# A three-stage vision tower kernel: the middle stage's PSUM rotation widened from 22 to 24 places, and steps of VectorE, ScalarE and SyncE put in another order

## Chip, cores, metric

The kernel runs on one core of a Trainium2 chip, as one program. The metric is the device time of one execution in microseconds. All arithmetic is float32.

## The reference

The input is 64 images, cut into 64 patches each: 4096 tokens. In short:

```python
h = tok(x)                          # layernorm over 768 pixels, product to 256, layernorm
h = h + attn(layernorm(h))          # 16 heads of 16, softmax over the 64 patches of an image
h = h + ffn(layernorm(h))           # layernorm, 256 -> 1024, silu, -> 256, weights stored as integers with scales
h = h + mix(layernorm(h))           # u = silu(..), v = silu(..), Toeplitz mixing of v over patches, (u * y) @ o_w
h = h + moe(layernorm(h))           # router: 4 of 16 experts a token, gated, plus a shared expert for every token
```

In `moe` each token goes to the four best experts out of the two best groups of four; each expert is `silu(x @ gate) * (x @ up) @ down` with 256 hidden features, and the results are added with the router's weights. The shared expert has 512 hidden features.

## The kernel before

The kernel is written out by hand per engine: each engine has its own instruction stream, and semaphores carry every dependence. `pipeline(eng, turns, per, stages, peel)` gives the order: for each step s it calls each entry `(fn, lag)` of its list, in order, for item s - lag. So the lists are the order of work, and a larger lag puts a call one or more whole steps later. When the items run out, the steps go on with only those entries that have an item left (the drain).

There are three stages. The **first** (tokens, attention) takes 32 tiles of 128 tokens. TensorE's list per step is scores (lag 3), patches_out (0), o_turn (4), queries_keys (2), project (4), p_turn (3), values (2), a_turn (1), heads_out (3); in the profile these are lines 1484, 1440, 1516, 1460, 1523, 1496, 1471, 1448 and 1507. ScalarE's list (L933) has `exponentials` (L911), `o_turned` (L923, copies the turned attention output out of PSUM for the projection), `qk_read` (`qT` L887, `kT` L894), `p_turned` (L916), `v_read` (L905), `a_turned` (L877) and `store_h1`. The product `values` writes the bank that `kT` was read from.

The **middle** stage (feed-forward, mixing, router, shared expert) takes 16 items of two tiles. TensorE's list is B_STEPS: fc1, xxT, gu, o, count, down, v, u, fc2, n2T, xmT, mix, router. `gu` and `down` are the shared expert's two products, seven and eight steps behind. An item's results go to `out` in DRAM (`store_h3`), come back into `sh_y` (`load_back`, L642, two DMAs), VectorE adds the shared expert's output (`shared_out`, L1229; `shared_hidden`, L1223, makes the hidden values from what ScalarE, L982, took through silu), and `store_shared` (L622, two DMAs) writes the sum. `choose` and `place` rank the experts and count rows; GpSimd scatters the tokens into `rows_dram`, one region per expert (L843).

PSUM has eight banks. `Turns` lays the uses of a step out as a row of places (22 in all, of which fc1 and gu take 4 each, v, u and mix 2 each) and gives place p bank p mod 8. `Turns.free` makes TensorE wait, before it writes a place, until the last use of the same bank has been read; it goes back eight places at a time and passes over places whose item doesn't exist.

After the last item's `place`, VectorE computes where each expert's rows start and which rows each tile takes (`slot_tables`, L1328 to L1353, once) and which expert each of 143 tiles has (`slot_experts`, L1368 to L1375, once). SyncE writes 128 rows of padding behind each of the 16 experts' rows (`end_regions`, L651 and L652: it loads a row number and issues a DMA, 16 times), and loads the first eight tiles of rows (`first_rows`, L655 and L656).

SyncE's order of the middle stage is one list:

```python
pipeline(sp, B_TURNS, B_PER, [(load_h1, 0), (load_experts, 0), (store_shared, SHARED_LAG + 2), (load_back, SHARED_LAG + 1), (store_h3, 4),
                              (load_down, 4), (end_regions, 5), (first_rows, 6)], peel=3)
```

with SHARED_LAG = 7. `load_back` waits until the item's `store_h3` and the `store_shared` of two items before have landed; `store_shared` waits for `shared_out`.

The **expert** stage runs 143 tiles of 128 rows: turn (L1687), gate/up (L1679), down (L1696), and GpSimd adds the rows into `out` (L865). TensorE enters it when all of `gu` and `down` have been read.

Of the kernel before, what the change touches and what calls it, by code (L numbers as in the profile page):

```python
# [11 lines left out]
P = 128  # L12
# [121 lines left out]
class Turns:  # L134
# [15 lines left out]
    def free(self, pe, g, stage, off):  # L150
# [5 lines left out]
        while True:  # L156
# [5 lines left out]
            other, there = self.uses[k]  # L162
            n = self.per[other]
# [14 lines left out]
def build(nc, io, debug=()):  # L178

    with ExitStack() as ctx:  # L180
# [9 lines left out]
        def dram(name, shape, dt=F32):  # L190
# [235 lines left out]
                   ("n2T", 0), ("xmT", 3), ("mix", 2), ("router", 3)]  # L426
        b_banks = Turns([(stage, (j - lag) * PRODUCTS[stage] + c) for j in range(B_PER) for stage, lag in B_STEPS
                         for c in range(PRODUCTS[stage])],
                        {stage: n * B_PER for stage, n in PRODUCTS.items()}, B_TURNS, b_read, 0, 8, peel=2)
# [15 lines left out]
        def item(g, j):  # L445
            return g * B_PER + j
# [52 lines left out]
        def _(sp):  # L499
# [145 lines left out]
            def end_regions(g, j):  # L645

                if isinstance(g, int) and item(g, j) == ITEMS - 1:
                    sp.wait_ge(zeros_stored, 48)
                    sp.wait_ge(ends_known, 1)
                    for n in range(EXPERTS):  # L650
                        end = sp.value_load(end_rows[0:1, n:n + 1], min_val=0, max_val=EXPERTS * REGION - P)  # L651
                        sp.dma_start(rows_dram[bass.ds(end, P), :], pad_rows[:]).then_inc(pads_in, 16)  # L652
# [5 lines left out]
            def first_rows(g, j):  # L658

                if isinstance(g, int) and item(g, j) == ITEMS - 1:  # L660
# [6 lines left out]
                    for t in range(XG):  # L667
                        load_rows(t)

            pipeline(sp, B_TURNS, B_PER, [(load_h1, 0), (load_experts, 0), (store_shared, SHARED_LAG + 2), (load_back, SHARED_LAG + 1), (store_h3, 4),  # L670
                                          (load_down, 4), (end_regions, 5), (first_rows, 6)], peel=3)
# [202 lines left out]
        def _(act):  # L874
# [58 lines left out]
            pipeline(act, GROUPS, G, [(store_h1, 5), (exponentials, 3), (o_turned, 4), (qk_read, 2), (p_turned, 3),  # L933
# [87 lines left out]
        def _(dve):  # L1021
# [273 lines left out]
            def place(g, j):  # L1295
# [17 lines left out]
                at_least(dve, rows_made, item(g, j) * 3 + 3)  # L1313

            cn = [0]

            def slot_tables(g, j):
# [10 lines left out]
                dve.tensor_copy(end_rows[:], next_row[:]).then_inc(ends_known, 1)  # L1328
# [26 lines left out]
            def slot_experts(g, j):  # L1355
# [25 lines left out]
                (slot_tables, 4), (shared_out, SHARED_LAG + 1),  # L1381
                (norm_h1, 0), (norm_h3, 3), (v_bias, 2), (h2_made, 1), (gated, 2), (slot_experts, 5)], peel=2)
# [36 lines left out]
        def _(pe):  # L1419
# [238 lines left out]
            for name, lag in B_STEPS:  # L1658
                b_steps.append((b_stage[name], lag))
# [98 lines left out]
```

## Time and profile before

| | us |
|---|---|
| median of 3 runs | 1445.15 (1444.08 to 1451.47) |
| the profiled execution | 1445.07 |
| its span in the profile | 1443.3 |
| TensorE busy | 1366.6 (95% of the span) |
| VectorE / ScalarE / GpSimd busy | 765.6 / 632.5 / 677.1 |

The profile gives the start and duration of every instruction, by line of the kernel, and for idle time in front of one the instruction that released it. In an order of time, instructions of one line that follow each other are merged into one row: start, time from its first start to its last end, engine, line, what it writes and reads, how many, and in brackets the idle time before it. PE is TensorE, DVE VectorE, ACT ScalarE, SPq SyncE's DMA queue. Tensor names are those of the underlying memory, so several tiles share one (`work`, `expert_d`, `expert_gu`).

### The profile page before, as it was taken

How to read it: one execution, taken by the hardware profiler on the slowest of the kernel's cores; microseconds unless marked ns; L12 is line 12 of the kernel's file. 1: busy time of each engine (PE TensorE's matmuls, PEld its weight loads, DVE VectorE, ACT ScalarE, POOL GpSimd, SP SyncE). 2: the span in 40 equal slices, each digit the busy share in tenths (PEclk: the TensorE clock that was granted, in tenths of full speed). 3: DMA queues.
4: the chain of work that ended last, by engine and by line, in shares of the span. 5: the costliest groups of instructions: out<-in, count | busy, mean ns of one | idle time of the engine just before them, and what ended most of it. 6: DMA issues, size and time to landing. Idle time of an engine off the chain costs nothing. (4 is left out here: it accounts for less than half of the span.)

```text
span 1443.3 us, 32728 instructions
## 1 busy us (share of the span) xinstructions
PE 1366.6 (95%) x11002; PEld 1195.1 (83%) x11002; DVE 765.6 (53%) x2184; ACT 632.5 (44%) x1311; POOL 677.1 (47%) x898
## 2 busy tenths in 40 slices
PE   7999999994999999999999999888999999999997
PEld 6888888883787888888888888767899999998996
DVE  6778777752246776555555554573233333333332
ACT  1664665562333333333333223311456556565563
POOL 5445444431433765444444454630265555555555
PEclk9999999996999999999999999999999999999999
DMA  8842222302400111111111111254265555555554
GB/s 317 279 129 83 99 98 94 113 15 99 175 16 15 69 61 55 63 58 55 55 55 59 63 55 56 88 190 157 54 112 96 102 95 101 97 99 92 98 100 65
DMA packets 93952, 136.55 MB, mean 95 GB/s; under 512 B 15361, under 2 KB 79489, under 8 KB 93057
## 3 DMA queue, kind: packets, MB, share of 16 engines
q1 hardware_dynamic: 62480, 93.12, 19.9%
q0 software_dynamic: 26736, 37.64, 14.6%
q10 hardware_dynamic: 4608, 4.20, 0.9%
q8 instruction: 68, 1.11, 0.3%
q14 instruction: 60, 0.48, 0.1%
HBM read 77.75 MB, written 57.16 MB: 93 GB/s over the span
## 5 line engine op out<-in xcount | busy, mean ns | idle before, releaser
L865 POOL DMA_INDIRECT out<-o_w,work x143 | 222.3, 1555 | 237.9 <-issue 171.8
L1679 PE MATMUL ps<-fc_w 128*128 128x128 f32 x2288 | 278.9, 275 | 0.3 <-ACT fc_w L998 0.3
L1679 PEld LDWEIGHTS ps<-fc_w 128*128 128x128 f32 x2288 | 266.8, 192 | 0.5 <-ACT fc_w L998 0.5
L1404 DVE TENSOR_TENSOR uv_w<-uv_w,ps 128x256 f32<-128x256 f32 x143 | 60.3, 421 | 256.9 <-ACT uv_w L1016 256.9
L1008 ACT ACTIVATE fc_w<-expert_gu 128x1024 f32 x143 | 151.2, 1057 | 38.7 <-issue 38.7
L843 POOL DMA_INDIRECT rows_dram<-work,to_rows x128 | 127.8, 999 | 51.2 <-issue 51.2
L1696 PE MATMUL ps<-expert_d,uv_w 128*128 x572 | 147.2, 380 | 0.2 <-DVE uv_w L1404 0.2
L1561 PE MATMUL ps<-work,sh_gu 128*128 128x256 f32 x512 | 120.3, 396 | 9.0 <-DVE work L1229 8.8
L776 POOL TENSOR_TENSOR b_var<-b_mv,eps_col 128x2 f32<-128x2 f32 x48 | 9.7, 202 | 246.2 <-DVE b_mv L1152 245.9
L1561 PEld LDWEIGHTS ps<-work,sh_gu 128*128 128x128 f32 x512 | 100.8, 199 | 24.6 <-issue 10.2
L1561 PE MATMUL ps<-expert_d,fc_w 128*128 128x256 f32 x512 | 116.4, 386 | 2.3 <-ACT expert_d L948 2.3
L1554 PE MATMUL ps<-fc_w,expert_d 128*128 128x256 f32 x512 | 113.2, 379 | 0.9 <-ACT expert_d L959 0.9
L1016 ACT ACTIVATE uv_w<-ps 128x256 f32<-128x256 f32 x143 | 54.9, 384 | 128.7 <-PE ps L1679 128.6
L1561 PEld LDWEIGHTS ps<-expert_d,fc_w 128*128 128x128 f32 x512 | 97.4, 193 | 16.0 <-ACT expert_d L948 3.1
L1554 PEld LDWEIGHTS ps<-fc_w,expert_d 128*128 128x128 f32 x512 | 97.2, 190 | 14.5 <-ACT expert_d L959 1.3
L1696 PEld LDWEIGHTS ps<-expert_d,uv_w 128*128 128x128 f32 x572 | 97.8, 191 | 7.9 <-issue 0.5
L966 ACT ACTIVATE expert_d<-expert_d 128x512 f32<-128x512 f32 x32 | 19.7, 630 | 178.7 <-DVE expert_d L1191 178.7
L738 POOL TENSOR_TENSOR ve<-mv,eps_col 128x1 f32<-128x1 f32 x96 | 20.3, 212 | 157.0 <-DVE mv L1056 157.0
L1440 PE MATMUL ps<-expert_gu 128*128 128x256 f32 x384 | 92.6, 392 | 0.0
L911 ACT ACTIVATE work<-work 128x1024 f32<-128x1024 f32 x32 | 33.8, 1057 | 112.7 <-DVE work L1106 112.7
L1440 PEld LDWEIGHTS ps<-expert_gu 128*128 128x128 f32 x384 | 71.7, 193 | 13.8 <-issue 5.0
L1174 DVE SCALAR_TENSOR_TENSOR work<-ps,work 128x512 f32<-128x512 f32 x16 | 11.1, 692 | 127.7 <-PE ps L1554 127.7
(208 smaller groups left out, 2563.2 us busy)
## 6 DMA issues: line engine op xcount, KB each, us to landing
work<-rows_dram SPq DMA_DIRECT2D x143, 144.0 KB, 2.5
expert_gu<-in_x SPq DMA_DIRECT2D x32, 384.0 KB, 3.7
expert_gu<-in_xT SPq DMA_DIRECT2D x32, 384.0 KB, 3.1
out<-work SPq DMA_DIRECT2D x64, 128.0 KB, 2.4
h_dram<-work ACTq DMA_DIRECT2D x32, 128.0 KB, 1.7
work<-h_dram SPq DMA_DIRECT2D x32, 128.0 KB, 2.8
work<-out SPq DMA_DIRECT2D x32, 128.0 KB, 2.7
expert_d<-in_expert_d SPq DMA_DIRECT2D x1, 4096.0 KB, 16.7
```

The lines of the kernel that those rows point to most:

```text
L738: pool.tensor_tensor(ve[:, which, j4:j4 + 1], mv[:, which, j4, 1:2], eps_col[:], ALU.add).then_inc(ve_done[which], 1)
L843: pool.indirect_dma_start(rows_dram, bass.IndirectOffsetOnAxis(ap=to_rows[:, j % 2, t, k:k + 1], axis=0), xm[:, j % 2, t, :], None).then_i ...
L865: pool.indirect_dma_start(out, bass.IndirectOffsetOnAxis(ap=xg[:, j % XG, ID:ID + 1].bitcast(I32), axis=0), y[:, j % G, :], None, compute_ ...
L911: act.activation(e[:, j % G], e[:, j % G], ACT.Exp, scale=HD ** -0.5).then_inc(e_done, 1)
L1008: act.activation(w_now[:, j % 2].rearrange("p k n -> p (k n)"), expert_gu[:, bass.ds(e_of, 1), :, :].rearrange("p e k n -> p (e k n)"), AC ...
L1016: act.activation(act_g[:, j % G, :], ps[:, b, 0:FE], ACT.Silu).then_inc(act_g_done, 1)
L1404: dve.tensor_tensor(hT[:, j % G].rearrange("p k t -> p (k t)"), act_g[:, j % G, :], ps[:, b, FE:2 * FE], ALU.mult).then_inc(d_read["gu"], 1)
L1440: ins = pe.matmul(ps[:, b, 0:DIM], xT_in[:, j % G, k, :], tok_wc[:, k, :], start=(k == 0), stop=(k == KX - 1))
L1554: ins = pe.matmul(ps[:, b, col:col + width], left(k), right(k), start=(k == 0), stop=(k == chunks - 1))
L1561: ins = pe.matmul(ps[:, b, half * H * P:(half + 1) * H * P], w[:, k, col:col + P], src[:, k, :], start=(k == 0), stop=(k == KD - 1))
L1679: ins = pe.matmul(ps[:, b, c * P:(c + 1) * P], w_now[:, j % 2, k, c * P:(c + 1) * P], xgT[:, j % G, k, :], start=(k == 0), stop=(k == KD - 1))
L1696: ins = pe.matmul(ps[:, b, 0:DIM], hT[:, j % G, k, :], expert_d[:, bass.ds(e_of, 1), k, :].rearrange("p e n -> p (e n)"), start=(k == 0), ...
```

## The change

Four edits. (1) B_STEPS gets two places that nothing uses, so a step has 24 places, a multiple of the eight banks; `Turns.free` passes over them. (2) VectorE's `slot_tables` and `slot_experts` come one step later each (lags 5 and 6), and the copy of the end rows that SyncE's pads need moves out of `slot_tables` into `place`. (3) On ScalarE, first stage, `o_turned` stands in front of `exponentials`. (4) On SyncE the reload stands in front of the store of the item before, the pad rows come in two parts of eight in two steps, and the first eight row loads as three and five, in steps 7 and 8 behind, in front of the stores of their step.

```diff
@@ Turns.free
             other, there = self.uses[k]
+            if other not in self.read:
+                continue
             n = self.per[other]
@@
         B_STEPS = [("fc1", 1), ("xxT", 2), ("gu", SHARED_LAG), ("o", 3), ("count", 4), ("down", SHARED_LAG + 1),
                    ("v", 2), ("u", 2), ("fc2", 1),
-                   ("n2T", 0), ("xmT", 3), ("mix", 2), ("router", 3)]
-        b_banks = Turns([(stage, (j - lag) * PRODUCTS[stage] + c) for j in range(B_PER) for stage, lag in B_STEPS
-                         for c in range(PRODUCTS[stage])],
-                        {stage: n * B_PER for stage, n in PRODUCTS.items()}, B_TURNS, b_read, 0, 8, peel=2)
+                   ("n2T", 0), ("xmT", 3), ("unused", 0), ("mix", 2), ("router", 3), ("unused2", 0)]
+        uses_of = {"unused": 1, "unused2": 1, **PRODUCTS}
+        b_banks = Turns([(stage, (j - lag) * uses_of[stage] + c) for j in range(B_PER) for stage, lag in B_STEPS
+                         for c in range(uses_of[stage])],
+                        {stage: n * B_PER for stage, n in uses_of.items()}, B_TURNS, b_read, 0, 8, peel=2)
@@ SyncE
-            def end_regions(g, j):
-
-                if isinstance(g, int) and item(g, j) == ITEMS - 1:
-                    sp.wait_ge(zeros_stored, 48)
-                    sp.wait_ge(ends_known, 1)
-                    for n in range(EXPERTS):
-                        end = sp.value_load(end_rows[0:1, n:n + 1], min_val=0, max_val=EXPERTS * REGION - P)
-                        sp.dma_start(rows_dram[bass.ds(end, P), :], pad_rows[:]).then_inc(pads_in, 16)
+            def end_regions(part):
+
+                def step(g, j):
+                    if isinstance(g, int) and item(g, j) == ITEMS - 1:
+                        sp.wait_ge(zeros_stored, 48)
+                        sp.wait_ge(ends_known, 1)
+                        for n in range(part * EXPERTS // 2, (part + 1) * EXPERTS // 2):
+                            end = sp.value_load(end_rows[0:1, n:n + 1], min_val=0, max_val=EXPERTS * REGION - P)
+                            sp.dma_start(rows_dram[bass.ds(end, P), :], pad_rows[:]).then_inc(pads_in, 16)
+                return step
...
-                    for t in range(XG):
+                    for t in range(3):
                         load_rows(t)
 
-            pipeline(sp, B_TURNS, B_PER, [(load_h1, 0), (load_experts, 0), (store_shared, SHARED_LAG + 2), (load_back, SHARED_LAG + 1), (store_h3, 4),
-                                          (load_down, 4), (end_regions, 5), (first_rows, 6)], peel=3)
+            def more_rows(g, j):
+
+                if isinstance(g, int) and item(g, j) == ITEMS - 1:
+                    for t in range(3, XG):
+                        load_rows(t)
+
+            pipeline(sp, B_TURNS, B_PER, [(load_h1, 0), (load_experts, 0), (load_back, SHARED_LAG + 1), (first_rows, 7), (more_rows, 8),
+                                          (store_shared, SHARED_LAG + 2), (store_h3, 4),
+                                          (load_down, 4), (end_regions(0), 5), (end_regions(1), 6)], peel=3)
@@ ScalarE, first stage
-            pipeline(act, GROUPS, G, [(store_h1, 5), (exponentials, 3), (o_turned, 4), (qk_read, 2), (p_turned, 3),
+            pipeline(act, GROUPS, G, [(store_h1, 5), (o_turned, 4), (exponentials, 3), (qk_read, 2), (p_turned, 3),
                                       (v_read, 2), (a_turned, 1)], peel=2)
@@ VectorE, place
                 at_least(dve, rows_made, item(g, j) * 3 + 3)
+                if isinstance(g, int) and item(g, j) == ITEMS - 1:
+                    dve.tensor_copy(end_rows[:], next_row[:]).then_inc(ends_known, 1)
@@ VectorE, slot_tables
-                dve.tensor_copy(end_rows[:], next_row[:]).then_inc(ends_known, 1)
@@ VectorE's list
-                (slot_tables, 4), (shared_out, SHARED_LAG + 1),
-                (norm_h1, 0), (norm_h3, 3), (v_bias, 2), (h2_made, 1), (gated, 2), (slot_experts, 5)], peel=2)
+                (slot_tables, 5), (shared_out, SHARED_LAG + 1),
+                (norm_h1, 0), (norm_h3, 3), (v_bias, 2), (h2_made, 1), (gated, 2), (slot_experts, 6)], peel=2)
@@ TensorE
             for name, lag in B_STEPS:
-                b_steps.append((b_stage[name], lag))
+                if name in b_stage:
+                    b_steps.append((b_stage[name], lag))
```

## Rows read from the trace of the kernel before

**Rows 1.** Busy us of each engine by stretch, then granted clock, DMA share, GB/s.

```profile
27.00:337.00 310.00, 297.22 (x3883) 258.03 (x3883) 225.37 (x456) 181.24 (x443) 130.59 (x242) 1.00 0.34 115
...
440.00:905.00 465.00, 459.09 (x2910) 383.67 (x2908) 275.06 (x822) 151.57 (x327) 235.47 (x346) 1.00 0.17 56
...
968.00:1018.00 50.00, 38.62 (x160) 32.47 (x160) 17.07 (x41) 5.67 (x13) 7.22 (x8) 0.93 0.51 164
```

**Rows 2.** Order of time on TensorE, end of the middle stage (sh_gu is gu, sh_d down).

```profile
936.64 7.14 PE L1561 MATMUL ps<-work,sh_gu 128*128 128x256 f32 x32 [0.17 <-DVE expert_d L1200]
...
963.98 3.70 PE L1554 MATMUL ps<-sh_d,a_rows 128*128 128x256 f32 x16
971.95 8.83 PE L1561 MATMUL ps<-work,sh_gu 128*128 128x256 f32 x32 [4.27 <-DVE work L1229]
...
999.38 8.83 PE L1561 MATMUL ps<-work,sh_gu 128*128 128x256 f32 x32 [3.67 <-DVE work L1229]
...
1011.50 3.62 PE L1554 MATMUL ps<-sh_d,a_rows 128*128 128x256 f32 x16
1018.09 0.63 PE L1687 MATMUL ps<-ident,work 128*128 128x128 f32 x4 [2.98 <-issue]
```

**Rows 3.** Order of time on VectorE in the same stretch.

```profile
935.81 1.28 DVE L1200 TENSOR_TENSOR expert_d<-expert_d,ps 128x512 f32<-128x512 f32 x2 [4.60 <-PE ps L1604]
...
966.77 0.17 DVE L1328 CAST end_rows<-next_row 128x16 int32<-128x16 f32 x1
...
971.11 0.69 DVE L1229 TENSOR_TENSOR work<-ps,work 128x512 f32<-128x512 f32 x1
...
984.88 2.53 DVE L1368 TENSOR_TENSOR work<-ends_b,tile_no 128x2288 f32<-128x2288 f32 x1
...
991.18 0.74 DVE L1223 TENSOR_TENSOR work<-work,ps 128x256 f32<-128x256 f32 x2
...
1017.30 0.69 DVE L1229 TENSOR_TENSOR work<-ps,work 128x512 f32<-128x512 f32 x1 [4.91 <-DMA work<-out]
```

**Rows 4.** Order of time on SyncE's queue: pads, first rows, the last reload.

```profile
976.79 16.74 SPq L652 DMA_DIRECT2D rows_dram<-pad_rows  x16
...
997.32 8.49 SPq L656 DMA_DIRECT2D work<-rows_dram  x8
...
1013.81 1.29 SPq L642 DMA_DIRECT2D work<-out  x2
```

**Rows 5.** A steady step: VectorE's read of fc2, TensorE's next fc1.

```profile
865.01 0.69 DVE L1174 SCALAR_TENSOR_TENSOR work<-ps,work 128x512 f32<-128x512 f32 x1 [8.96 <-PE ps L1554]
...
867.98 4.35 PE L1561 MATMUL ps<-expert_d,fc_w 128*128 128x256 f32 x19
```

**Rows 6.** Order of time on ScalarE, first stage: an early tile's kT, then a steady tile.

```profile
29.24 1.51 ACT L894 ACTIVATE expert_d<-ps,kb_par,head_parity 128x128 f32<-128x128 f32 x4 [0.18 <-PE ps L1460]
...
259.22 1.06 ACT L911 ACTIVATE work<-work 128x1024 f32<-128x1024 f32 x1 [3.43 <-DVE work L1106]
260.18 0.61 ACT L923 ACTIVATE work<-ps,qkv_b 128x128 f32<-128x128 f32 x2
260.68 0.63 ACT L887 ACTIVATE expert_gu<-ps,qkv_b 128x128 f32<-128x128 f32 x2
261.42 1.51 ACT L894 ACTIVATE expert_d<-ps,kb_par,head_parity 128x128 f32<-128x128 f32 x4
```

**Rows 7.** Order of time on TensorE, same tiles: v, the output transposes, v.

```profile
30.80 1.09 PE L1471 MATMUL ps<-work,expert_gu 128*64 128x128 f32 x16 [1.60 <-ACT expert_d L894]
...
259.22 0.38 PE L1516 MATMUL ps<-ident,expert_d 128*128 128x128 f32 x2
...
263.06 1.09 PE L1471 MATMUL ps<-work,expert_gu 128*64 128x128 f32 x16
```

**Rows 8.** The last tile of the first stage: exponential on ScalarE, p-transposes on TensorE.

```profile
335.06 1.06 ACT L911 ACTIVATE work<-work 128x1024 f32<-128x1024 f32 x1 [3.40 <-DVE work L1106]
...
338.07 1.92 PE L1496 MATMUL ps<-ident,work 128*128 128x128 f32 x8
```

## Prediction

> **What bounds the kernel now.** I read the busy times by stage first. In the first stage (27 to 337 us) TensorE is busy 297 of 310 us, in the steady middle stage (440 to 905) 459 of 465, each at full granted clock; but from 968 to 1018, where the middle stage runs dry before the expert stage begins, it is busy 38.6 of 50 us, at a mean clock of 0.93 [rows 1]. So steady TensorE work sets the time and an edit pays only where TensorE stands. I then went to TensorE's order of time there [rows 2]. In these last steps only the shared expert is left: per item a gate/up product (`gu`, 32 matmuls) and a down product (16). `gu` of item 13 waits 4.27 us and that of item 15 waits 3.67 us, both until `shared_out` (L1229) has run on VectorE, and the first matmul of the expert stage, at 1018.09, comes after another 2.98 us. After the waits of 4.27 and 3.67 us `gu` takes 8.83 us instead of 7.14: the granted clock fell from 2.4 to 1.2 GHz for part of it, 1.7 us each time.
>
> Why L1229 is late stands in two other orders of time. VectorE runs the slot tables from 966.77 to 971.11 and only then `shared_out(11)` [rows 3]. SyncE issues 16 pad rows in 16.74 us from 976.79 and 8 row loads in 8.49 us from 997.32, both in front of the store and reload of later items; its last reload goes out at 1013.81 and VectorE's last L1229 has waited 4.91 us for that DMA when it starts at 1017.30 [rows 3, 4]. The chain there is pads, reload, L1229, `gu`.
>
> **The rotation of 24.** Each PSUM use waits for the read of the use eight places back. With 22 places an item, `gu`'s first bank was last used by the first `mix` bank of the step before; when `mix` has run out, the search goes on to `down`, which is why `gu` waits for L1229. With 24 places the bank of a stage is the same in each step: first `gu` follows second `mix`, and in the drain its own previous product, read about 8 us earlier. The wait for L1229 is gone. The unused places are skipped, so such a bank's follower looks 16 places back.
>
> What it adds: in steady steps the closest new pair is the first `fc1` bank behind `fc2`. VectorE has read `fc2` at 865.01 + 0.69 = 865.70, the next `fc1` starts at 867.98: 2.28 us in hand [rows 5]. Cost 0, covered by two transposes, `mix` and `router`; were the cover gone it could cost at most what L1174 takes, 0.69 us in each of 16 steps, 11 us. One real cost is at 936.64: VectorE's two reads of `mix` run 935.81 to 937.09 [rows 3], `gu` started after the first and must now wait for the second: +0.6 us [rows 2, 3]. At the end, `down(15)` must wait for the read of `down(14)`: +1.1 us, inside the sum below.
>
> **The end of the middle stage, step by step.** `down(11)` lets `gu(13)` go at 967.4 [rows 2], plus the 0.6: 968.0. From there TensorE's chain is `gu` 6.98 (7.14 less the overlap with the next) and `down` 3.45 a step: `gu(14)` starts at 978.5, `gu(15)` at 988.9 and `down(14)` at 995.9.
>
> VectorE: the hidden product of item 13 ends about 1.1 us behind its `gu`, at 976.1; the slot tables (now one step later, 4.35 us from 966.77 to 971.11 [rows 3], less the copy that moves into `place`) end at 980.4, `shared_out(12)` at 981.1, `shared_out(13)` at 989.9. The expert tables took from 984.88 to 991.18, 6.3 us [rows 3]; now they lie in 989.9 to 996.2, and behind them are queued the four hidden products of item 15 (2 us, alternating with ScalarE): 998.2. `down(14)` is free of that; `shared_out(14)` ends at 1000.3, `down(15)` runs 1000.4 to 1004.1, `shared_out(15)` to 1004.9. The expert stage begins at 1005.0.
>
> SyncE must keep up. The end rows are copied at 966.94 as before. Store of item 11 at 969.1 (two DMAs, 1.3 us), eight pads at 1.09 us (16.74 us for 16 [rows 4]) to 979.6, reload of 13 to 981.0, store of 12 to 982.5, eight pads to 991.3, reload of 14 to 992.7, three row loads (about 4 us: 1.06 each from 8.49 for 8, and 0.8 ahead of the first) to 996.6, store of 13. A pair of DMAs is usable 3.5 us after its first issue (1013.81 to 1017.30 [rows 3, 4]), so the store has landed at 1000.2, the reload of 15 goes out then and is there at 1003.7. VectorE needs it at 1004.2: half a microsecond in hand, and the tightest place of the change. The other five row loads follow until 1007; the fourth tile is needed near 1011. Moving the reload in front of the store costs nothing in steady steps: it waits for a store of two items before, and the stores and `store_h3` that stand behind that wait are not due. The reload of item 12 now goes right behind the 4 MB load of the down weights, but it is needed only at 980.4; before, it went out at 973.
>
> Sum of this stretch: 1018.09 - 1005.0 = **-13.1 us**, the 0.6 included and the two slow-clock losses (3.4) among what goes.
>
> **ScalarE's order in the first stage.** Per tile ScalarE did exponential (ready 259.22), `o_turned`, `qT`, then `kT` from 261.42; TensorE's `v` product at 263.06 needs `kT`, which ends at 261.42 + 1.51 = 262.93 [rows 6, 7]. Now `o_turned` is first and cannot begin before the transposes started at 259.22 are there (259.22 + 0.38, about 259.64 [rows 7]), so the exponential waits 0.42 us behind it though its input is ready. Starts follow each other by 0.25 for a 128-column copy and 0.96 behind the exponential (259.22 to 260.18), so `kT` begins at 259.64 + 0.5 + 0.96 + 0.5 = 261.60, 0.18 later. How much is in hand: `v` could follow `kT` by 0.05 us (29.24 + 1.51 = 30.75 to 30.80, a place where it did wait [rows 6, 7]), it follows by 0.13 or less; 0.07 is in hand, so **+0.11 us a tile**. Bounds: 0, and 0.42 if nothing is in hand. 26 of the 32 tiles run like this one: +2.9 us, between 0 and 10.9.
>
> It gives back where the exponential itself is late (two tiles behind the dequantisation, the last two full tiles): the 0.5 us of `o_turned` (260.18 to 260.68) leaves the way from exponential to `kT` [rows 6]: -0.5 each, an estimate, -2.0. In the last step the p-transposes (338.07) waited for `o_turned` and the projection behind the exponential of 335.06 [rows 8]; they can now start at 335.06 + 1.06 + 0.05 = 336.2: -1.9. Nothing hides the end of this stage, as the middle stage loads what it stores. Sum of the first stage -1.0, between -4 and +7.
>
> **Sum.** -13.1 - 1.0 = -14.1. The profiled execution took 1445.07 us (span 1443.3 and 1.8 around it), 0.1 below the median of the runs, so I sum against it: 1431.0 us.
>
> **Rivals.** (1) *SyncE is late.* If the pads or the store of item 13 land 3 us later than I reckoned, for instance because the scatters and the weight load fill the DMA engines, the reload of 15 is what VectorE waits for and the expert stage starts at 1008 to 1009: 1435 us. For it: 0.5 us in hand; against: pads went out evenly at 1.09 us. (2) *ScalarE's shift is paid in full*, 0.42 us a tile: +8 us, 1439 us. For it: `kT` to `v` is the closest meeting of the stage; against: `kT` also waited for its own product, which takes up 0.24 of the shift. (3) *The end stays bound* by pads and row loads, which are not fewer but split: the last two waits (3.67 and 2.98) and one slow `gu` (1.7) remain: +8.3, 1439 us. (4) *Slower: the clock.* The new 0.1 us pause in front of each `v`, at every tile, brings the granted clock down to 1.2 GHz for stretches that cost 1.7 us each, as after the waits near 970 and 999 [rows 2]. Every second tile would be +22 us: 1453 us; from nine stretches on the kernel is slower than before. Against it: from 27 to 337 us the clock is full, with small pauses of the same kind in it [rows 1]. The Trainium skill, "TensorE: Matmul & The Clock Gate", section "A second HAM failure mode: psum-queue depth-cycling", speaks for this rival: it says that frequent tiny idles between groups of matmuls, from cycling through PSUM banks, make the clock go back and forth between its levels. By that rule the middle stage too would show drops, and [rows 1] show none in 465 us.
>
> **Chances.** Forecast 0.68; (1) 0.12; (2) 0.08; (3) 0.08; (4) 0.04. A measurement of this kernel tells about 0.5%, 7.2 us, from no change, so faster means under 1437.9: the forecast and (1), 0.80. (2) and (3) fall within 0.5%: 0.16. Slower: 0.04. The range goes from the first stage without its loss (1427) to (2) and (3) (1439).
>
> **What would show it.** Right: no wait for L1229 in front of `gu`; `gu(13)` follows `down(11)` at once; both `gu(13)` and `gu(15)` at 7.1 us; pads in two groups of eight; the expert stage starts about 14 us earlier; first-stage period up by about 0.1 us a tile and the last proj no longer behind the exponential; `fc1` without waits. Wrong: a wait of more than 1 us for the reload in front of the last L1229 (rival 1), a period longer by 0.3 or more (2), `fc1` waiting for `fc2`, or new stretches at 1.2 GHz (4).

## The result and the profile after

| | before | after |
|---|---|---|
| median, us | 1447.45 (1444.08 to 1451.47, 4 runs) | 1431.32 (1429.96 to 1434.32, 4 runs) |
| ratio, 95% interval | | 0.9891 (0.9874 to 0.9908) |
| the profiled execution | 1445.07 | 1430.14 |
| its span | 1443.3 | 1428.4 |

The kernel became 1.1% faster. The forecast was 1431.0 us, from 1427 to 1439. The sum was made against the profiled execution of before, whose span fell by 14.9 us; -14.1 was forecast. The medians lie 16.1 us apart, as the profiled execution of before was 2.4 us below its median. That forecast and measurement agree so well is partly luck, since one term was missed and another came in from a side that the change does not touch. So I split the span at places that both traces show:

| stretch, on TensorE | before | after | difference |
|---|---|---|---|
| start to scores of tile 0 | 32.19 | 33.67 | +1.48 |
| to scores of tile 31 | 299.55 | 300.09 | +0.54 |
| to the first matmul of the middle stage | 26.86 | 23.11 | -3.75 |
| to `gu(11)` | 578.04 | 578.55 | +0.51 |
| to the first matmul of the expert stage | 81.45 | 67.61 | -13.84 |
| to the end | 425.25 | 425.38 | +0.13 |

The busy times of the page of after, and its table by stretch (busy us of each engine, granted clock, DMA share, GB/s), to hold against [rows 1]:

```profile
PE 1363.9 (95%) x11002; PEld 1192.3 (83%) x11002; DVE 765.8 (54%) x2184; ACT 630.2 (44%) x1311; POOL 676.6 (47%) x898
```

```profile
27.00:337.00 310.00, 301.31 (x3890) 259.32 (x3888) 226.14 (x459) 178.06 (x442) 130.86 (x243) 1.00 0.35 115
...
440.00:905.00 465.00, 458.46 (x2909) 383.10 (x2908) 274.99 (x824) 152.44 (x326) 234.35 (x348) 1.00 0.18 56
...
968.00:1004.00 36.00, 33.93 (x158) 29.11 (x156) 17.33 (x45) 6.00 (x14) 6.50 (x7) 1.00 0.54 179
```

The last row is the change: from 968 us until the expert stage starts, TensorE is busy 33.9 of 36 us at full clock, where it was 38.6 of 50 at 0.93. TensorE's order of time there (start, duration, idle time before it), which answers to [rows 2]:

```profile
935.42 7.14 PE L1574 MATMUL ps<-work,sh_gu 128*128 128x256 f32 x32 [0.76 <-DVE expert_d L1212]
...
953.98 8.57 PE L1574 MATMUL ps<-work,sh_gu 128*128 128x256 f32 x32
...
966.29 7.07 PE L1574 MATMUL ps<-work,sh_gu 128*128 128x256 f32 x32
...
987.01 7.07 PE L1574 MATMUL ps<-work,sh_gu 128*128 128x256 f32 x32
993.91 3.62 PE L1567 MATMUL ps<-sh_d,work 128*128 128x256 f32 x16
998.40 3.69 PE L1567 MATMUL ps<-sh_d,a_rows 128*128 128x256 f32 x16 [0.88 <-DVE work L1241]
1003.03 0.63 PE L1701 MATMUL ps<-ident,work 128*128 128x128 f32 x4 [0.94 <-issue]
```

No `gu` waits for `shared_out` (now L1241), and the two products of 8.83 us, `gu(13)` and `gu(15)`, take 7.07. `gu(12)`, at 953.98, stays slow: 8.57 us, and 8.84 before, in both kernels behind waits of 1.48 and 0.75 us that the change does not touch. Of the 13.84 us of this stretch 10.0 are waits (4.27, 0.87, 3.67 and 2.98 us before, 0.88 and 0.94 after) and 3.5 are the two products, so the clock alone is a quarter of the gain. One wait each is left in front of `down(15)` and of the expert stage. Who ends the last one stands in VectorE's and SyncE's orders of time, which answer to [rows 3] and [rows 4]:

```profile
987.21 0.69 DVE L1241 TENSOR_TENSOR work<-ps,work 128x512 f32<-128x512 f32 x1 [2.62 <-PE ps L1567]
...
1002.24 0.69 DVE L1241 TENSOR_TENSOR work<-ps,work 128x512 f32<-128x512 f32 x1 [3.98 <-DMA work<-out]
```

```profile
969.97 8.16 SPq L656 DMA_DIRECT2D rows_dram<-pad_rows  x8
978.24 1.35 SPq L645 DMA_DIRECT2D work<-out  x2
...
981.98 8.17 SPq L656 DMA_DIRECT2D rows_dram<-pad_rows  x8
...
992.93 2.61 SPq L661 DMA_DIRECT2D work<-rows_dram  x3
995.58 1.32 SPq L625 DMA_DIRECT2D out<-work  x2
998.74 1.29 SPq L645 DMA_DIRECT2D work<-out  x2
```

The last `shared_out` starts at 1002.24. `down(15)` ended at 998.40 + 3.69 = 1002.09, and the reload issued at 998.74 is put down as what came last: 3.50 us from issue to use, as before. The product and the reload end together. Nothing is in hand there, and other traces of this order show the reload later still, as told below.

In the first stage, TensorE in a steady tile and at the end of the stage ([rows 7, 8] of before):

```profile
263.56 1.03 PE L1536 MATMUL ps<-work 128*128 128x256 f32 x4
264.42 1.04 PE L1509 MATMUL ps<-ident,work 128*128 128x128 f32 x8
265.51 1.09 PE L1484 MATMUL ps<-work,expert_gu 128*64 128x128 f32 x16
...
335.80 1.13 PE L1536 MATMUL ps<-work 128*128 128x256 f32 x4 [0.72 <-ACT work L935]
338.18 1.09 PE L1509 MATMUL ps<-ident,work 128*128 128x128 f32 x8 [1.25 <-ACT work L923]
340.01 1.13 PE L1520 MATMUL ps<-expert_d 128*64 128x34 f32 x32 [0.74 <-ACT expert_d L928]
```

and ScalarE in the same steady tile ([rows 6] of before):

```profile
261.97 0.63 ACT L935 ACTIVATE work<-ps,qkv_b 128x128 f32<-128x128 f32 x2 [3.85 <-PE ps L1529]
262.49 1.06 ACT L923 ACTIVATE work<-work 128x1024 f32<-128x1024 f32 x1
...
263.93 1.53 ACT L906 ACTIVATE expert_d<-ps,kb_par,head_parity 128x128 f32<-128x128 f32 x4
```

`kT` (L906) ends at 265.46, `v` (L1484) starts at 265.51; the transposes in front of it also end at 265.46, and matmuls that follow without a wait start a little before the modelled end of the last one (264.42 against 263.56 + 1.03 = 264.59). So `v` starts late by about a tenth of a microsecond. The period from scores to scores is 9.73 us, and was 9.60.

### The profile page after: what moved, and what is told of

Same layout as the page of the kernel before. It is cut to its first block, busy times and chain, and to the rows that moved or that the text cites. A ratio compares the mean times of both kernels' runs of the same rounds, so it can differ in the third digit from the quotient of the medians.

```text
span 1428.4 us, 32729 instructions
## 1 busy us (share of the span) xinstructions
PE 1363.9 (95%) x11002; PEld 1192.3 (83%) x11002; DVE 765.8 (54%) x2184; ACT 630.2 (44%) x1311; POOL 676.6 (47%) x898
## 4 chain that ended last, share of the span: by engine, by line
PE 51%; POOL 13%; issue 11%; DMA 8%; ACT 8%; DVE 5%; POOLq 3%; SPq 2%; ACTq 0%; DVEq 0%
PE ps L1567 17%; PE ps L1574 16%; POOL out L877 10%; DMA out<-o_w,work 7%; PE ps L1453 6%; ACT expert_d L906 3%; PE ps L1484 2%; PE ps L1520 2%; POOLq L873 2%; PE ps L1693 1%; PE ps L1497 1%; ACT work L923 1%; ACT expert_gu L899 1%; PE ps L1560 1%; ACT expert_d L960 1%
## 5 line engine op out<-in xcount | busy, mean ns | idle before, releaser
L1574 PE MATMUL ps<-work,sh_gu 128*128 128x256 f32 x512 | 116.4, 386 | 0.8 <-DVE expert_d L1212 0.8
L971 ACT ACTIVATE expert_d<-ps,fc_b 128x256 f32<-128x256 f32 x128 | 53.7, 471 | 51.5 <-PE ps L1574 51.4
## 6 DMA issues: line engine op xcount, KB each, us to landing
expert_d<-in_expert_d SPq DMA_DIRECT2D x1, 4096.0 KB, 16.1
```

The lines of the kernel that those rows point to most:

```text
L971: ins = act.activation(hidT[:, 2 * c + k, :], ps[:, b_bank("fc1", j, c), k * H * P:(k + 1) * H * P], ACT.Silu, bias=fc1_b[:, 2 * c + k:2 * ...
L1574: ins = pe.matmul(ps[:, b, half * H * P:(half + 1) * H * P], w[:, k, col:col + P], src[:, k, :], start=(k == 0), stop=(k == KD - 1))
```

## The experiments

My theory was that of the forecast: the three waits in front of `gu` and the expert stage go because the rotation unties `gu` from `shared_out` and, separately, because SyncE and VectorE deliver earlier; the first stage gives a microsecond. The rivals were that one of the two alone does it, that the clock does it, and that SyncE's chain still sets the end. I compare stretches of the trace beside the times, since the start of the program (to the scores of tile 0) varied between 32.1 and 34.9 us among kernels with the same start.

### Each part alone

**ScalarE's order alone**, everything else as before:

```diff
-            pipeline(act, GROUPS, G, [(store_h1, 5), (exponentials, 3), (o_turned, 4), (qk_read, 2), (p_turned, 3),
+            pipeline(act, GROUPS, G, [(store_h1, 5), (o_turned, 4), (exponentials, 3), (qk_read, 2), (p_turned, 3),
```

> The kernel before with only ScalarE's new order in the first stage. My theory (the shift is mostly absorbed, and late exponentials give back): steady period 9.72 us a tile instead of 9.60, the two tiles behind the dequantisation at 10.3 and 10.4 instead of 11.0 and 11.2, the last two at 8.8 and 8.4 instead of 9.3 and 8.9, and the p-transposes of the last tile 4.4 us behind its scores instead of 6.3. Sum +3.3 - 1.4 - 1.0 - 1.9 = -1.0: 0.999 of the time before, 'same'. Rival (the shift is paid in full): 10.0 us a tile and +8 us. Rival (the order is what brought the kernel its 16 us): -10 us or more. The end of the middle stage should look as before: waits of 4.3, 0.9, 3.7 and 3.0 us.

**The rotation alone** (and the lines that pass over the unused places):

```diff
-                   ("n2T", 0), ("xmT", 3), ("mix", 2), ("router", 3)]
+                   ("n2T", 0), ("xmT", 3), ("unused", 0), ("mix", 2), ("router", 3), ("unused2", 0)]
```

> The kernel before with only the rotation of 24 places. My theory (the rotation alone only moves the wait, because the reloads still stand behind 16 pads and 8 row loads on SyncE): gu(13) follows down(11) without a wait and gu(15) too, but down(15) then waits for the read of down(14), and that for its reload issued near 1007, so the expert stage starts 79 to 81 us after gu(11) instead of 81.5: -1 us in all, 'same'. Rival (TensorE's waits for VectorE were the whole cost): the expert stage starts about 70 us after gu(11), -11 us.

**SyncE's and VectorE's orders alone**, with 22 places and ScalarE as before:

```diff
-                (slot_tables, 4), (shared_out, SHARED_LAG + 1),
+                (slot_tables, 5), (shared_out, SHARED_LAG + 1),
...
-            pipeline(sp, B_TURNS, B_PER, [(load_h1, 0), (load_experts, 0), (store_shared, SHARED_LAG + 2), (load_back, SHARED_LAG + 1), (store_h3, 4),
-                                          (load_down, 4), (end_regions, 5), (first_rows, 6)], peel=3)
+            pipeline(sp, B_TURNS, B_PER, [(load_h1, 0), (load_experts, 0), (load_back, SHARED_LAG + 1), (first_rows, 7), (more_rows, 8),
+                                          (store_shared, SHARED_LAG + 2), (store_h3, 4),
+                                          (load_down, 4), (end_regions(0), 5), (end_regions(1), 6)], peel=3)
```

> The changed kernel with the old rotation of 22 places and ScalarE's old order: only the orders of VectorE and SyncE are new. My theory: gu still waits for the sum of the step before, about 1 us for gu(13), 2.8 us for gu(14) (whose sum now has the slot tables in front) and 1 us for gu(15), and one gu may run partly at the lower clock; the reloads are in time. Expert stage 71 to 73 us after gu(11) instead of 81.5: -8 to -10 us. Rival (the orders do nothing without the rotation): -3 us or less.

**Rotation and orders**, all but ScalarE's edit:

```diff
-            pipeline(act, GROUPS, G, [(store_h1, 5), (o_turned, 4), (exponentials, 3), (qk_read, 2), (p_turned, 3),
+            pipeline(act, GROUPS, G, [(store_h1, 5), (exponentials, 3), (o_turned, 4), (qk_read, 2), (p_turned, 3),
```

> The changed kernel with ScalarE's old order, so rotation and orders together. My theory: the end of the middle stage as in the changed kernel, expert stage 67.6 us after gu(11), first stage as before (9.60 us a tile): -13 us, within 2 us of the changed kernel. With the rotation alone at -1 and the orders alone at -9 the two together are worth more than their sum. Rival (they overlap, so that either would do): no better than the better one of the two. Rival (ScalarE's order carries the gain): 1440 us or more.

Measured (the kernel before beside them: 1446.85 us, 1444.09 to 1451.54, 20 runs):

| | median, us | ratio to before, 95% interval | tile period | scores(31) to middle stage | `gu(11)` to expert stage |
|---|---|---|---|---|---|
| before | | | 9.60 | 26.86 | 81.45 |
| ScalarE alone | 1443.95 | 0.9982 (0.9969 to 0.9994) | 9.72 | 23.23 | 80.65 |
| rotation alone | 1446.04 | 0.9997 (0.9985 to 1.0009) | 9.60 | 27.33 | 81.35 |
| orders alone | 1439.08 | 0.9955 (0.9941 to 0.9970) | 9.60 | 26.07 | 73.21 |
| rotation and orders | 1434.41 | 0.9922 (0.9905 to 0.9938) | 9.60 | 26.44 | 68.70 |
| all | 1431.32 | 0.9891 (0.9874 to 0.9908) | 9.73 | 23.11 | 67.61 |

The last row is the first measurement of above, with its own runs of before (1447.45 us) beside it.

In the last stretch the rotation alone is worth 0.1 us, the orders alone 8.2, both together 12.8. The parts don't add. I had expected it so (81.35 us stands beside 79 to 81, 73.2 beside 71 to 73), but both together came 1.1 us later than the 67.6 that I expected, and 3.1 us above the changed kernel instead of within 2. TensorE and SyncE's queue in the kernel with the rotation alone show why:

```profile
971.16 7.07 PE L1564 MATMUL ps<-work,sh_gu 128*128 128x256 f32 x32
...
1002.23 5.38 PE L1557 MATMUL ps<-sh_d,work 128*128 128x256 f32 x16 [3.29 <-DVE work L1232]
1014.49 6.32 PE L1557 MATMUL ps<-sh_d,a_rows 128*128 128x256 f32 x16 [6.88 <-DVE work L1232]
```

```profile
979.63 16.82 SPq L655 DMA_DIRECT2D rows_dram<-pad_rows  x16
...
1010.20 1.30 SPq L645 DMA_DIRECT2D work<-out  x2
```

`gu(13)` waits for nothing any more, but the wait has only moved behind it, to `down(14)` and `down(15)` (3.29 and 6.88 us), since the reload still stands behind sixteen pads. With the orders alone it is the other way round; TensorE, at the end of the middle stage:

```profile
970.16 7.14 PE L1574 MATMUL ps<-work,sh_gu 128*128 128x256 f32 x32 [0.87 <-DVE work L1241]
...
983.41 8.83 PE L1574 MATMUL ps<-work,sh_gu 128*128 128x256 f32 x32 [2.65 <-DVE work L1241]
...
996.57 7.14 PE L1574 MATMUL ps<-work,sh_gu 128*128 128x256 f32 x32 [0.88 <-DVE work L1241]
```

The data is there in time, but every `gu` still waits for `shared_out`, once behind the slot tables (2.65 us, and 1.7 us at the lower clock), otherwise for the turn-round of TensorE to VectorE and back (0.87). So the rival "one of them alone" falls.

ScalarE's edit is worth 1446.85 - 1443.95 = 2.9 us alone (0.9 to 4.5 by the interval; I had expected 1.0), and the stretch behind scores(31) takes 23.1 to 23.9 us in the versions that have it and 26.1 to 27.3 in those without. Its cost in steady tiles is there too, 0.12 us a tile. TensorE in the kernel before, at the end of the first stage:

```profile
336.82 1.46 PE L1523 MATMUL ps<-work 128*128 128x256 f32 x4 [3.75 <-ACT work L923]
338.07 1.92 PE L1496 MATMUL ps<-ident,work 128*128 128x128 f32 x8
340.67 1.93 PE L1507 MATMUL ps<-expert_d 128*64 128x34 f32 x32 [0.69 <-ACT expert_d L916]
```

The projection waits 3.75 us for the exponential and for `o_turned` behind it, and then the products run at 1.2 GHz: the transposes take 1.92 us instead of the 1.09 of after.

### SyncE's chain

**The pads in one block** again, as before, with all else changed:

```diff
-                                          (load_down, 4), (end_regions(0), 5), (end_regions(1), 6)], peel=3)
+                                          (load_down, 4), (end_regions(0), 5)], peel=3)
...
-                        for n in range(part * EXPERTS // 2, (part + 1) * EXPERTS // 2):
+                        for n in range(EXPERTS):
```

> The changed kernel with the 16 pads in one block in the first of the two steps. My theory (SyncE's queue has about half a microsecond in hand, so splitting is worth what the reload of item 13 gains): pads from 970 to 986.5, the reload of 13 goes out at 986.6 instead of 978.2 and is there at 990.1, 2.3 us after VectorE wants it; expert stage 69 to 70 us after gu(11) instead of 67.6 (+1.5 to +2.5). Rival (TensorE alone sets this stretch, SyncE has slack): 67.6, no change. Rival (the split is most of the gain): +8 or more.

**The slot tables a step earlier** again:

```diff
-                (slot_tables, 5), (shared_out, SHARED_LAG + 1),
+                (slot_tables, 4), (shared_out, SHARED_LAG + 1),
```

> The changed kernel with the slot tables one step earlier again, in front of shared_out(11). My theory (gu no longer needs shared_out, so TensorE doesn't see it at once, but the store of item 11 and with it the whole chain on SyncE starts 4.3 us later, and the reload of item 15 is the tight one): no wait in front of gu(13), reload of 15 about 4.3 us later, expert stage 71 to 72 us after gu(11) instead of 67.6. Rival (with the rotation in place the tables' position costs nothing): 67.6. Rival (TensorE still waits for the tables): gu(13) waits 4 us.

**All eight rows in front of the store**:

```diff
-                    for t in range(3):
+                    for t in range(XG):
                         load_rows(t)
...
-                    for t in range(3, XG):
+                    for t in range(0):
                         load_rows(t)
```

> The changed kernel with all eight first row loads in front of the store of item 13, instead of three. My theory (the chain store 13 landed, reload 15, last sum is critical to within about 1 us): five more loads at 1.09 us put the reload of 15 5.4 us later, and the expert stage starts 72 to 73 us after gu(11) instead of 67.6. Rival (SyncE isn't on the path): 67.6 to 68.

Measured: from `gu(11)` to the expert stage 71.97, 70.90 and 74.29 us, against 67.61; one time each, 1435.69, 1436.51 and 1440.3 us. SyncE's queue and TensorE with the pads in one block:

```profile
971.28 17.56 SPq L656 DMA_DIRECT2D rows_dram<-pad_rows  x16
988.94 1.35 SPq L645 DMA_DIRECT2D work<-out  x2
```

```profile
1002.01 5.38 PE L1567 MATMUL ps<-sh_d,a_rows 128*128 128x256 f32 x16 [3.65 <-DVE work L1241]
```

I expected 1.5 to 2.5 us and it was 4.4. The reload of item 13 goes out 9.9 us later than after, counted from `gu(11)`, `shared_out(13)` waits for it and stands in front of the 6 us of expert tables; `down(15)` pays 3.65 us for that, and another 1.7 us at the lower clock (5.38 against 3.69), which I had left out. So here it is the reload of item 13 that sets the end, by way of `down(15)`, and not the last one.

SyncE's queue with the tables early, and TensorE behind it:

```profile
1003.25 1.29 SPq L645 DMA_DIRECT2D work<-out  x2
```

```profile
1007.57 1.09 PE L1701 MATMUL ps<-ident,work 128*128 128x128 f32 x4 [4.22 <-issue]
```

The tables in front of `shared_out(11)` do not stop TensorE, as the rotation has untied `gu`: `gu(13)` starts 30.9 us behind `gu(11)`, as after. They delay the store of item 11 and with it everything in SyncE's queue; the last reload goes out 66.6 us behind `gu(11)` instead of 63.3, and the stretch grows by the same 3.3 (I had expected 4.3; against the second trace of the changed kernel, below, it is 2.3). And with eight rows first, SyncE's queue and VectorE's last sum:

```profile
995.58 8.12 SPq L661 DMA_DIRECT2D work<-rows_dram  x8
...
1006.90 1.29 SPq L645 DMA_DIRECT2D work<-out  x2
```

```profile
1010.45 0.69 DVE L1241 TENSOR_TENSOR work<-ps,work 128x512 f32<-128x512 f32 x1 [10.65 <-DMA work<-out]
```

Five more row loads at 1.1 us each in front of the store are 5.5 us; the other 1.1 of the last reload's 6.6 is that the row loads began later against `gu(11)`, as they do in all traces of this order but the first (below), and the stretch grew by 6.7. Three edits on three sides of the same queue, and each shows at the end, two of them by the last reload. It is the tightest place of the changed kernel, as the forecast had it, and tighter than the forecast had it.

### What is left in the first stage, and a version that is faster

**Two unused places in the first stage's rotation**, so that `v` writes another bank than the one `kT` was read from:

```diff
-        A_STEPS = [("tok", 0, 1), ("oT", 4, 1), ("qk", 2, 2), ("proj", 4, 1), ("pT", 3, 2), ("v", 2, 1), ("anT", 1, 1),
-                   ("pv", 3, 1)]
+        A_STEPS = [("tok", 0, 1), ("oT", 4, 1), ("qk", 2, 2), ("proj", 4, 1), ("pT", 3, 2), ("unused", 0, 1), ("v", 2, 1),
+                   ("anT", 1, 1), ("unused2", 0, 1), ("pv", 3, 1)]
```

> The changed kernel with 12 places instead of 10 in the first stage's rotation over four banks, so that v writes the bank that proj and not kT was read from. My theory (v's wait for kT's read is what the new order of ScalarE costs, 9.73 instead of 9.60 us a tile): 9.60 us a tile again with the late tiles still at 10.3 or less, 3.3 us less in the first stage, 0.998 of the changed kernel's time. Rival (the longer period comes from the exponential being later for the p-transposes): it stays at 9.73.

Measured: 1429.47 us (4 runs), ratio to before 0.9883 (0.9848 to 0.9918). The period is 9.60 us again, and `v` starts before the modelled end of the transposes, where after it started behind it:

```profile
262.33 1.04 PE L1509 MATMUL ps<-ident,work 128*128 128x128 f32 x8
263.30 1.09 PE L1484 MATMUL ps<-work,expert_gu 128*64 128x128 f32 x16
```

That shows that the 0.12 us a tile came from the order of the banks and not from the later exponential, whose place is unchanged: scores(1) to scores(31) is 4.0 us shorter than after. That it was `kT`'s bank is read from `v`'s start; the two places give other products of the stage other banks too. The span of this execution is no shorter (1429.25 against 1428.4): scores(1) came 0.8 us later, the end of the stage took 0.7 more (two of its last products ran partly at 1.2 GHz: 1.69 us for 1.13 and 0.69 for 0.44), and this execution had the reload of item 15 late, as below (68.79 us in the last stretch, and 1.7 more behind it). The gain in the whole time, 0.002 by expectation, is not resolved by these runs.

**Three edits more**: the places above; the middle stage's two unused places in front of `fc2`, so that `gu(11)` does not wait for the second mix bank; and SyncE's store in front of the row loads of its step:

```diff
-                   ("v", 2), ("u", 2), ("fc2", 1),
-                   ("n2T", 0), ("xmT", 3), ("unused", 0), ("mix", 2), ("router", 3), ("unused2", 0)]
+                   ("v", 2), ("u", 2), ("unused", 0), ("unused2", 0), ("fc2", 1),
+                   ("n2T", 0), ("xmT", 3), ("mix", 2), ("router", 3)]
...
-            pipeline(sp, B_TURNS, B_PER, [(load_h1, 0), (load_experts, 0), (load_back, SHARED_LAG + 1), (first_rows, 7), (more_rows, 8),
-                                          (store_shared, SHARED_LAG + 2), (store_h3, 4),
+            pipeline(sp, B_TURNS, B_PER, [(load_h1, 0), (load_experts, 0), (load_back, SHARED_LAG + 1), (store_shared, SHARED_LAG + 2),
+                                          (first_rows, 7), (more_rows, 8), (store_h3, 4),
```

> The changed kernel with three more edits: 12 places in the first stage's rotation, both unused places of the middle stage's rotation in front of fc2 instead of behind xmT and router, and on SyncE the store in front of the first rows. My theory: 9.60 us a tile; no extra 0.6 us in front of gu(11), whose bank then follows the first mix bank; reload of 15 about 1.7 us earlier, so that the last sum waits for TensorE and not for the reload, expert stage 67.5 us after gu(11). Sum -3.3 - 0.6 - 0.5 = -4.4 against the changed kernel, ratio to it 0.997. Rival (the earlier first stage gives the gain back, as the reload and the waits for DMAs set the end anyway): within 0.1% of the changed kernel.

**SyncE's order of that version alone**, and **the changed kernel once more** beside both:

> The changed kernel with only SyncE's store in front of the first rows. My theory (reload of 15 hangs on the landing of store 13, which stands behind three row loads): store 13 goes out 3.9 us earlier, the reload of 15 then goes out right behind the row loads, about 1.7 us earlier than in the changed kernel, and the last shared_out waits for TensorE instead of the DMA. The expert stage 67.4 to 67.6 us after gu(11), at the lower end of what the changed kernel's versions show (67.6 to 68.8). Rival (another wait is as late): 68.5 or more.

> The changed kernel itself, beside the version with three more edits, for a comparison on the same chip, and for a second trace of it. My theory: about 0.989 of the kernel before; first stage 9.73 us a tile and 23 us from the last scores to the middle stage, as a property of the order and not of one execution; expert stage 67.6 to 68.8 us after gu(11), since TensorE and the reload arrive within about 1 us of each other. Rival (the 1.8 us beyond the forecast at the end of the first stage were luck of that execution): 25 us there.

Measured (before beside them: 1447.07 us, 1445.30 to 1449.06, 7 runs):

| | median, us | ratio to before, 95% interval | tile period | `gu(11)` to expert stage | span |
|---|---|---|---|---|---|
| three edits more | 1425.68 | 0.9857 (0.9841 to 0.9874) | 9.60 | 67.52 | 1423.78 |
| SyncE's order alone | 1429.84 (one run) | | 9.73 | 67.50 | 1428.08 |
| the changed kernel again | 1432.51 | 0.9903 (0.9886 to 0.9919) | 9.73 | 68.62 | 1430.38 |

Three edits more make the fastest kernel of the study: 1425.68 / 1432.51 = 0.995 of the changed kernel on the same chip, 6.8 us where I had expected 4.4, and the two intervals against before do not overlap. The three were not run one by one. By the traces, which differ by 6.6 us, 4.0 lie between scores(1) and scores(31) and 1.1 from `gu(11)` to the expert stage; 1.7 lie ahead of scores(1), where the start also varies by itself, 0.6 in the rest of the middle stage and in the expert stage, and 0.8 are given back at the end of the first stage. Its `gu(11)` no longer waits:

```profile
930.73 7.14 PE L1574 MATMUL ps<-work,sh_gu 128*128 128x256 f32 x32
```

The changed kernel run again shows what a late reload costs. SyncE's queue with its order alone, then SyncE's queue and TensorE of the changed kernel in this second execution:

```profile
993.02 1.29 SPq L625 DMA_DIRECT2D out<-work  x2
995.69 2.60 SPq L661 DMA_DIRECT2D work<-rows_dram  x3
998.40 1.34 SPq L645 DMA_DIRECT2D work<-out  x2
```

```profile
994.26 2.61 SPq L661 DMA_DIRECT2D work<-rows_dram  x3
996.92 1.32 SPq L625 DMA_DIRECT2D out<-work  x2
1000.08 1.29 SPq L645 DMA_DIRECT2D work<-out  x2
```

```profile
1004.47 0.63 PE L1701 MATMUL ps<-ident,work 128*128 128x128 f32 x4 [1.94 <-issue]
1005.35 3.56 PE L1693 MATMUL ps<-fc_w 128*128 128x128 f32 x16 [0.26 <-ACT fc_w L1010]
```

With the store first, the reload goes out 1.7 us earlier than in this second execution although `gu(11)` is 0.2 us later in that trace (counted from `gu(11)` 62.4 us, against 64.2 here and 63.3 in the first execution), and the row loads lie under the store's flight time. The time of one run, 1429.84 us, is too near to the changed kernel's to tell a gain. In the changed kernel the reload is now 1.3 us later than in its first execution (1000.08 against 998.74; 0.9 counted from `gu(11)`), TensorE stands 1.94 us instead of 0.94, and its first expert product of 16 matmuls takes 3.56 us. Rotation and orders without ScalarE's edit had the same: a reload 64.4 us behind `gu(11)`, a wait of 2.01 us, a product of 3.58. The first execution, with the earlier reload, is the exception: the reload of item 14 goes out 54.8 us behind `gu(11)` in the first execution of the changed kernel and 55.5 to 56.0 in the seven other traces that have SyncE's queue as in the changed kernel up to there. The 16 pads take 16.3 us in it and 16.7 to 17.4 in the others. Why the pads vary is open.

The end of the first stage took 23.10 us again, so its 1.8 us beyond the forecast were not luck of one execution.

## Why the prediction was right, and where it was not

The forecast of 1431.0 stands beside 1431.3 measured, on the right side and inside the range. Point by point:

- **The waits for `shared_out` in front of `gu`**: gone, and `gu(13)` starts 30.87 us behind `gu(11)`, by the forecast 968.0 - 937.2 = 30.8. Right. The rotation alone shows that this by itself is worth nothing; the prediction told it together with the orders and so didn't say that each needs the other.
- **`gu(11)` waits for the second mix bank**, +0.6: it waits 0.76 instead of 0.17 us, 0.59. Right.
- **Steady `fc1` behind `fc2`**, cost 0: 458.5 of 465 us busy against 459.1 [rows 1], and no stretch of the middle stage grew but by that 0.5. Right.
- **`down(15)` waits 1.1 us for the read of `down(14)`**: 0.88, at 998.40. Right in kind, 0.2 too much.
- **The end of the middle stage, -13.1**: the two stretches around `gu(11)` give 0.51 - 13.84 = -13.3. From `gu(11)` to the expert stage 67.8 us were forecast, and 67.61 and 68.62 measured in two executions.
- **"Half a microsecond in hand" for the last reload**: this step failed. SyncE's side was right to 0.3 us against `gu(11)` (reload issued 1000.2 - 937.2 = 63.0, measured 998.74 - 935.42 = 63.3), and `down(15)` ended 0.2 early (66.7 behind `gu(11)` for 66.9): together they use up the half microsecond. Even the 0.3 is the difference of two errors: the store of item 13 went out 0.8 later than reckoned (60.2 behind `gu(11)` for 59.4) and landed 0.4 sooner (3.2 us to the reload for 3.6). In the first execution both ends meet; in three other traces with rotation and orders (without ScalarE's edit, with the places in the first stage, the changed kernel again) the reload is about a microsecond late, and the last `shared_out` starts 1.1 to 1.3 us behind the end of `down(15)`: the wait that the forecast named as a sign of being wrong. So rival (1) is not off the table: its mechanism is there in part, at 1 us instead of the 3 to 4 that I gave it, and where it shows, the clock adds 1.5 us in the first expert product. The chance of 0.12 for it at 1435 priced the wrong size.
- **The steady tile of the first stage, +0.11**: measured 0.12, and with the two unused places it goes. Right; rival (2), 0.42 a tile, falls.
- **The late tiles, -0.5 each**: the two behind the dequantisation gained 0.73 and 0.72 (11.02 to 10.29 and 11.15 to 10.43), the last two 0.53 and 0.51. An estimate 0.5 too small over all four.
- **The last exponential, -1.9**: the term that was mis-sized. The stretch fell by 3.75 us. The wait is worth the 1.9 that I reckoned; the other 1.85 is the clock. Before, TensorE stood 3.75 us in one piece in front of the projection, and the transposes and the probabilities' product behind it took 1.92 and 1.93 us; now it stands 0.72 and 1.25, and they take 1.09 and 1.13 at 2.4 GHz: 0.83 + 0.80, and 0.25 for the two transposes behind them. The size of this part is not a constant: the whole stretch took 26.1 to 27.3 us in the four traces of the old order and 23.1 to 23.9 in the nine of the new one. I had counted this effect in the middle stage (3.4 us) and not here, where the row of 1.92 us for eight transposes that take 1.04 in a steady tile was in front of me [rows 8].
- **Sum of the first stage, -1.0**: -3.2 measured from scores(0) on. The start of the program took 1.48 us more in this execution. That hid the missed term in the total.
- **Rival (3), the end stays bound by pads and rows**: it is not so with the pads split (TensorE stands 1.8 us instead of 11.8), and with them whole it is about half so: 71.97 us, 4.4 of the 8.3 that this rival asked for.
- **Rival (4), the clock**: `v` is late at each steady tile, and from 27 to 337 us the granted clock is 1.00 as before. The Trainium skill, "TensorE: Matmul & The Clock Gate", section "A second HAM failure mode: psum-queue depth-cycling", tells of a kernel whose frequent tiny idles between groups of matmuls, as it cycles through PSUM banks, made the clock go back and forth. This does not show here, at a tenth of a microsecond in each tile of 9.73.
- **The lower end of the range**, "the first stage without its loss (1427)": by the terms of the sum it is 1431.0 - 2.9 = 1428. The measured 1431.32 lies inside either way.

What stays open is why the start takes 32.1 to 34.9 us to scores(0) in kernels that are the same there; no experiment was aimed at it.

## What to carry over

When a wait has two causes in series, here a bank that ties one product to another item's read and a queue that delivers that read late, taking away the bank alone only moved the wait (0.1 us), the queue alone gave 8.2 us, and only both together gave 12.8; so follow what is late next before pricing a part alone. Put the transfer that the last consumer needs in front of bulk transfers of the same queue: here a store put in front of 2.6 us of row loads had its flight under them. And price a pause of TensorE with what follows it: the products behind it are in the trace at the lower clock, and their excess over the same product in a steady tile can go with the pause, as 1.85 us did at the end of the first stage.

## What I had not expected of the hardware

The clock of a product depended on the waits in front of it, but not on the length of the last one alone. TensorE ran on at 2.4 GHz behind waits of 0.88 and 0.94 us (`down(15)` 3.69 us, first expert product 2.05), and partly at 1.2 GHz behind waits of 1.94 and 2.01 (3.56 and 3.58 for 2.05), 2.65 (`gu` 8.83 for 7.14) and 3.65 (`down` 5.38 for 3.69): each time 1.5 to 1.7 us. But in the kernel before, the wait of 2.98 us in front of the expert stage [rows 2] cost nothing behind it:

```profile
1018.98 2.05 PE L1679 MATMUL ps<-fc_w 128*128 128x128 f32 x16 [0.25 <-ACT fc_w L998]
```

With ScalarE's order alone, a wait of 3.05 us at the same place was followed by 3.78 us for the same product. What makes the difference was not tested. A microsecond of delay in a DMA cost 2.5 us at the gate between two stages, 1.0 of wait and 1.5 in the first product, but the whole expert stage of that execution was only 0.5 us longer than in the first (425.92 against 425.38), as it also varies by itself; and the same kernel had the delay in one execution and not in the other.
